# Two fused layers with group norm: the rows of the gather in another order, and the statistics of x1 of the first pair ahead of the second pair

**Profiler page.** The page is one execution under the profiler, slowest core; times in us unless marked ns, Lnnn a source line. Parts: engine busy times, 40 slices in busy tenths (PEclk is TensorE's granted clock), DMA queues, the critical chain, the costliest instruction groups (busy, mean ns, idle before and its releaser), DMA issues.

```text
span 246.4 us, 3941 instructions; the slowest of 8 cores (237.8 to 246.4 us)
## 1 busy us (share of the span) xinstructions
PE 163.0 (66%) x1508; PEld 80.9 (33%) x1508; DVE 159.4 (65%) x388; ACT 111.9 (45%) x145; POOL 41.6 (17%) x48
## 2 busy tenths in 40 slices
PE   0030049997105668996999998575999999689200
PEld 0020025542002224341545643142646544236100
DVE  3978752747984269999738779936387787427300
ACT  2020001994700138577757795465144666546300
POOL 8933700000640011121110001611000000000000
PEclk9999999999955999999999999979799999899955
DMA  5999999994999997598999998999997468597996
GB/s 82 286 320 347 305 311 327 336 325 190 308 299 331 317 337 252 208 305 296 266 312 345 303 321 249 318 310 316 304 345 249 165 151 248 202 257 251 308 332 197
DMA packets 13267, 69.15 MB, mean 281 GB/s; under 512 B 3032, under 2 KB 3160, under 8 KB 13248
## 3 DMA queue, kind: packets, MB, share of 16 engines
q1 hardware_dynamic: 9056, 51.63, 66.2%
q0 software_dynamic: 4032, 17.27, 21.6%
q10 hardware_dynamic: 160, 0.00, 0.0%
HBM read 51.63 MB, written 25.69 MB: 314 GB/s over the span
## 4 chain that ended last, share of the span: by engine, by line
DMA 40%; PE 33%; DVE 8%; issue 4%; ACT 3%; SPq 2%; POOL 2%; another core or an unknown queue 1%; POOLq 0%
DMA shifted<-in_x,index 20%; DMA pairs<-in_x 14%; PE slot L748 10%; PE l_slot L723 10%; PE slot L703 9%; DMA out<-pairs 6%; DVE pairs L617 4%; DVE bn L515 2%; POOL shifted L381 2%; ACT pairs L408 2%; PE slot L723 2%; SPq L319 1%; ACT square_out L397 1%; PE l_slot L724 1%
## 5 line engine op out<-in xcount | busy, mean ns | idle before, releaser
L748 PE MATMUL slot<-pairs,w_plain 64*64 64x448 f32 x200 | 89.0, 573 | 8.2 <-DVE pairs L617 6.7
L749 PE MATMUL slot<-pairs,w_plain 64*64 64x448 f32 x200 | 89.1, 574 | 0.0
L703 PE MATMUL slot<-shifted,w_swapped 64*64 64x448 f32 x200 | 86.3, 556 | 3.1 <-remote 3.0
L704 PE MATMUL slot<-shifted,w_swapped 64*64 64x448 f32 x200 | 86.8, 558 | 0.0
L723 PE MATMUL l_slot<-pairs,w_scaled 64*64 64x448 f32 x200 | 79.1, 568 | 0.7 <-ACT pairs L408 0.7
L724 PE MATMUL l_slot<-pairs,w_scaled 64*64 64x448 f32 x200 | 79.0, 568 | 0.0
L515 DVE BATCH_NORM_STATS2 bn<-pairs 128x6 f32<-128x448 f32 x112 | 61.8, 612 | 5.7 <-DMA pairs<-in_x 5.7
L397 ACT ACTIVATE square_out<-pairs,shift_guess 128x1792 bf16<-128x1792 f32 (+1 forms) x32 | 51.2, 1599 | 25.2 <-DVE pairs L617 24.2
L617 DVE TENSOR_SCALAR_CACHE_REDUCE pairs<-slot,bias 128x896 f32<-128x896 f32 x39 | 44.7, 1145 | 26.0 <-PE slot L704 25.8
L381 POOL DMA_INDIRECT shifted<-in_x,index x28 | 28.0, 998 | 128.0 <-PE slot L704 58.2
L408 ACT ACTIVATE pairs<-l_slot,bias 128x896 f32<-128x896 f32 x39 | 37.8, 994 | 13.7 <-PE l_slot L724 13.7
(11 more groups left out here) (97 smaller groups left out, 163.5 us busy)
## 6 DMA issues: line engine op xcount, KB each, us to landing
pairs<-in_x SPq DMA_DIRECT2D x28, 896.0 KB, 17.0
out<-pairs SPq DMA_DIRECT2D x28, 448.0 KB, 6.6
out<-pairs SPq DMA_DIRECT2D x12, 896.0 KB, 7.4
out<-pairs SPq DMA_DIRECT2D x8, 224.0 KB, 4.8
shifted<-in_x,index POOLq DMA_INDIRECT x28, 24.4
params<-in_parameters SPq DMA_DIRECT2D x2, 119.5 KB, 3.5
offs<-in_offsets ACTq DMA_DIRECT2D x2, 0.5 KB, 2.6
```

Source lines behind the costliest of these rows:

```text
L703: nc.tensor.matmul(into[HIGH, :], weight[LOW, :], piece[LOW, :], start=False, stop=True)
L704: ins = nc.tensor.matmul(into[LOW, :], weight[HIGH, :], piece[HIGH, :], start=False, stop=True)
L748: nc.tensor.matmul(into[LOW, :], weight[LOW, :], piece[LOW, :], start=True, stop=False)
L749: ins = nc.tensor.matmul(into[HIGH, :], weight[HIGH, :], piece[HIGH, :], start=True, stop=False)
```

**Old kernel.**

| what | value |
| --- | --- |
| median of 3 runs | 250.56 us (249.04 to 250.82) |
| the profiled execution: time; span of its slowest core | 248.16 us; 246.4 us |
| spans of the 8 cores | 237.8 to 246.4 us |
| PE, DVE, ACT, POOL busy | 163.0, 159.4, 111.9, 41.6 us |
| DMA | 69.15 MB, mean 281 GB/s |
| chain that ended last | DMA 40%, PE 33%, DVE 8% |

**Reference program.**

```python
def _gn(v, G=32, eps=1e-5):                  # group norm over pairs of channels of one image
    g = v.reshape(B_, G, C_ // G, H_, W_)
    m = jnp.mean(g, axis=(2, 3, 4), keepdims=True)
    s = jnp.var(g, axis=(2, 3, 4), keepdims=True)
    return ((g - m) / jnp.sqrt(s + eps)).reshape(v.shape)

# layer 0: each input channel is shifted by its own (dh, dw), |dh|, |dw| < 3, then 64 -> 64 channels
x = x + _L0_conv_ref(_gn(x), L0_conv_weight, L0_conv_bias, L0_conv_offsets)
# layer 1: a 64 x 64 matrix with 8 entries in each row, applied to every pixel
x = x + _L1_conv_ref(_gn(x), L1_conv_weights)        # x is (64, 64, 112, 112), float32
```

**Change tried.** The rows of the gather (and with them the rows of the weights, statistics and masks that go with it) are permuted inside each 32 partitions: row q·32 + e·4 + b holds channel q·32 + b·8 + e. Two matrix products by a permutation put offsets and weights in this order. The statistics, weights and bias of x1 of pair 0 are computed ahead of the start of pair 1, between the last six pieces of the statistics of pair 1, and no longer during its first groups. Pair 1 is accompanied by seven duos in place of five, from its first chunk on, and pair 2 by five in place of seven.

```diff
-DUOS_AFTER = [(0,) * 7, (0, 0, 1, 1, 1, 1, 1), (1,) * 7, (1,) * 7]
+DUOS_AFTER = [(0,) * 7, (1,) * 7, (0, 0, 1, 1, 1, 1, 1), (1,) * 7]
+QUADRANT, SPREAD = 32, 8
+SPREAD_STEP = QUADRANT // SPREAD
...
-        chains = [("x", 0)]
-        for n in range(1, PAIRS):
+        chains = [("x", 0), ("x1", 0), ("x", 1)]
+        for n in range(2, PAIRS):
...
-        turns = x_turns(0) + x_turns(1)
+        turns = x_turns(0) + [("stats", x1_chain(0)), ("mean", x1_chain(0))] + x_turns(1)
...
+            V.scalar_tensor_tensor(to_other[:], row_channel[:, 1:2], float(PLANE), to_other[:], ALU.mult, ALU.add)
...
+            V.tensor_scalar(by_rows(spread), in_spread_order(params[:, IDENTITY:IDENTITY + P:HALVES]), 1.0, None, ALU.mult)
...
+            V.tensor_scalar(by_rows(spread_mean), in_spread_order(params[:, SAME_GROUP:SAME_GROUP + P:HALVES]),
+                            1 / HALVES, None, ALU.mult)
...
+            then(V.tensor_copy(offs_f[:, 1, :], slots[1][:, 1, 0:2]))
...
                 if n == 0:
-                    next_pieces(1, taken, PIECES)
+
+                    next_pieces(1, taken, PIECES - 6)
+                    x1_moments(0)
+                    next_pieces(1, PIECES - 6, PIECES - 4)
+                    x1_variance(0)
+                    next_pieces(1, PIECES - 4, PIECES - 2)
+                    dve.wait_ge(w1_taken, 1)
+                    x1_weights(0)
+                    next_pieces(1, PIECES - 2, PIECES)
+                    x1_bias(0)
                     x_variance(1)
-                    dve.wait_ge(w1_taken, 1)
                     x_weights(1)
                     edge(1, 0)
...
-                    ins = nc.tensor.matmul(bank[others, SWAPPED_STATS:SWAPPED_STATS + 3], group_mean[rows, :],
+                    ins = nc.tensor.matmul(bank[others, SWAPPED_STATS:SWAPPED_STATS + 3], spread_mean[rows, :],
...
+            for rows in (LOW, HIGH):
+                nc.tensor.matmul(slots[1][rows, 0, 0:C], spread[rows, :], params[rows, W0_ROW:W0_ROW + C],
+                                 start=True, stop=True)
+                ins = nc.tensor.matmul(slots[1][rows, 1, 0:2], spread[rows, :], offs_f[rows, 0, :], start=True, stop=True)
...
                 if n == 0:
+                    x1_group_stats(0)
+                    x1_mean_product(0)
                     x_group_stats(1)
```

More of the change, by code:

```diff
@@ L103, in build @@
         group_mean = sb("group_mean", [P, C])
+        spread_mean = sb("spread_mean", [P, C])
+        spread = sb("spread", [P, C])
         group_share = sb("group_share", [P, C])
@@ L124, in build @@
         offs = sb("offs", [P, 2], i32)
-        offs_f = sb("offs_f", [P, 2])
-        flat_shift = sb("flat_shift", [P, 1])
-        unmoved = sb("unmoved", [P, 1])
+        offs_f = sb("offs_f", [P, 2, 2])
+        flat_shift = sb("flat_shift", [P, 2])
+        unmoved = sb("unmoved", [P, 2])
+        row = sb("row", [P, 1], i32)
+        row_parts = sb("row_parts", [P, 3], i32)
+        row_channel = sb("row_channel", [P, 2])
         to_other = sb("to_other", [P, 1])
@@ L141, in build @@
         params_loaded, offsets_loaded = sem("params_loaded"), sem("offsets_loaded")
+        spread_ready, spread_done = sem("spread_ready"), sem("spread_done")
         matrices_ready, w1_spread, w1_placed = sem("matrices_ready"), sem("w1_spread"), sem("w1_placed")
@@ L242, in x_turns @@
             return [("stats", x_chain(n)), ("mean", x_chain(n))]
-        turns = x_turns(0) + x_turns(1)
+        turns = x_turns(0) + [("stats", x1_chain(0)), ("mean", x1_chain(0))] + x_turns(1)
         for n in range(1, PAIRS):
             for g in range(GROUPS):
-                if g == 2:
+                if n > 1 and g == 2:
                     turns.append(("stats", x1_chain(n - 1)))
-                if g == 4:
+                if n > 1 and g == 4:
                     turns.append(("mean", x1_chain(n - 1)))
@@ L363, in _ @@
         def _(pool):
-            nc.gpsimd.iota(start[:], [[CHUNK, CHUNKS]], base=HALO, channel_multiplier=PLANE).then_inc(starts_ready, 1)
+            nc.gpsimd.iota(row[:], [[0, 1]], base=0, channel_multiplier=1).then_inc(starts_ready, 1)
+            nc.gpsimd.iota(start[:], [[CHUNK, CHUNKS]], base=HALO, channel_multiplier=0).then_inc(starts_ready, 1)
             for j in range(CHUNKS):
@@ L439, in _ @@
                         layer0(g)
-                    if g == 2 and n > 0:
+                    if g == 2 and n > 1:
                         x1_root(n - 1)
@@ L459, in _ @@
                     square(0, GROUPS - 1, GROUPS)
+                    x1_root(0)
                     x_root(1)
@@ L484, in _ @@
             V.memset(x1_sums[:, :, 1, SQUARES:], 0.0)
-            dve.wait_ge(offsets_loaded, 32)
-            then(V.tensor_copy(offs_f[:], offs[:]))
-            then(V.scalar_tensor_tensor(flat_shift[:], offs_f[:, 0:1], float(W), offs_f[:, 1:2], ALU.mult, ALU.add))
+            dve.wait_ge(starts_ready, 1)
+            V.tensor_scalar(row_parts[:, 0:1], row[:], SPREAD_STEP - 1, None, ALU.bitwise_and)
+            V.tensor_scalar(row_parts[:, 1:2], row[:], P - QUADRANT, None, ALU.bitwise_and)
@@ new lines, in _ @@
+            then(V.tensor_scalar(row_parts[:, 2:3], row[:], QUADRANT - SPREAD_STEP, None, ALU.bitwise_and))
+            then(V.scalar_tensor_tensor(row_channel[:, 0:1], row_parts[:, 0:1], float(SPREAD), row_parts[:, 1:2],
+                                        ALU.mult, ALU.add))
+            then(V.scalar_tensor_tensor(row_channel[:, 1:2], row_parts[:, 2:3], 1 / SPREAD_STEP, row_channel[:, 0:1],
+                                        ALU.mult, ALU.add))
+            V.scalar_tensor_tensor(to_other[:], row_channel[:, 1:2], float(PLANE), to_other[:], ALU.mult, ALU.add)
@@ new lines, in in_spread_order, with by_rows @@
+            def in_spread_order(t):
+                return t.rearrange("p (q b e) -> p q e b", q=C // QUADRANT, e=SPREAD)
+            def by_rows(t):
+                return t[:].rearrange("p (q e b) -> p q e b", q=C // QUADRANT, e=SPREAD)
+            dve.wait_ge(params_loaded, 32)
+            V.tensor_scalar(by_rows(spread), in_spread_order(params[:, IDENTITY:IDENTITY + P:HALVES]), 1.0, None, ALU.mult)
+            dve.wait_ge(offsets_loaded, 32)
+            V.tensor_copy(offs_f[:, 0, :], offs[:]).then_inc(spread_ready, 1)
@@ new lines, in _ @@
+            V.tensor_scalar(identity[:], params[:, IDENTITY:IDENTITY + P:HALVES], 1.0, None, ALU.mult)
+            V.tensor_scalar(group_mean[:], params[:, SAME_GROUP:SAME_GROUP + P:HALVES], 1 / HALVES, None, ALU.mult)
+            V.tensor_scalar(by_rows(spread_mean), in_spread_order(params[:, SAME_GROUP:SAME_GROUP + P:HALVES]),
+                            1 / HALVES, None, ALU.mult)
+            V.tensor_scalar(group_share[:], params[:, SAME_GROUP:SAME_GROUP + P:HALVES], 1 / (HALVES * PLANE), None,
+                            ALU.mult).then_inc(matrices_ready, 1)
@@ L488, in _ @@
+            dve.wait_ge(spread_done, 1)
+            then(V.tensor_copy(offs_f[:, 1, :], slots[1][:, 1, 0:2]))
+            then(V.scalar_tensor_tensor(flat_shift[:], offs_f[:, :, 0], float(W), offs_f[:, :, 1], ALU.mult, ALU.add))
             then(V.tensor_scalar(unmoved[:], flat_shift[:], 0.0, None, ALU.is_equal))
-            then(V.scalar_tensor_tensor(gather_shift[:], unmoved[:], SKIPPED, flat_shift[:], ALU.mult, ALU.add))
+            then(V.scalar_tensor_tensor(gather_shift[:], unmoved[:, 1:2], SKIPPED, flat_shift[:, 1:2],
+                                        ALU.mult, ALU.add))
@@ L490, in _ @@
             then(V.tensor_tensor(gather_shift[:], gather_shift[:], to_other[:], ALU.add))
-            dve.wait_ge(starts_ready, 1)
+            dve.wait_ge(starts_ready, 2)
             for n in range(PAIRS):
@@ L494, in _ @@
                                 ALU.add, ALU.add).then_inc(index_ready, 1)
[L496 to L500, removed]
             for side in range(2):
@@ L505, in _ @@
                     past, op = ((0.0, ALU.is_lt), (float(PAD - 1), ALU.is_gt))[side]
[L506 to L510, removed]
+                    V.tensor_scalar(row_mask[:, side, k:k + 1], offs_f[:, 1, 0:1], float(k), past, ALU.add, op)
+                    V.tensor_scalar(col_mask[:, side, k:k + 1], offs_f[:, 1, 1:2], float(k), past, ALU.add, op)
+            V.tensor_scalar(w0_unmoved[:], params[:, W0_ROW:W0_ROW + C], unmoved[:, 0:1], None, ALU.mult)
+            w0_spread = slots[1][:, 0, 0:C]
+            then(V.tensor_scalar(w0_moved[:], w0_spread, unmoved[:, 1:2], None, ALU.mult))
+            then(V.tensor_tensor(w0_moved[:], w0_spread, w0_moved[:], ALU.subtract))
             def piece_stats(n, k):
@@ L650, in _ @@
                         edge(n, g // CHUNK_GROUPS + 2)
-                    if n > 0:
+                    if n > 1:
                         if g == 0:
@@ L834, in x1_mean_product @@
                 ins.then_inc(mean_ready, 1)
+            pe.wait_ge(spread_ready, 1)
+            pe.wait_ge(params_loaded, 32)
```

(6 more changed lines are left out.)

**After the run.** Faster: a run takes 3.4% less time than it did.

The changed kernel takes 242.09 us (median; 240.02 to 249.22) beside 249.8 us of the kernel before on the same chip: ratio 0.9658, 95% interval 0.9589 to 0.9728, so by the ratio about 8.5 us less. Measured again with the last group of experiments it took 240.57 us beside 246.84 us, ratio 0.9723 (0.9631 to 0.9814), about 6.8 us less.

What follows compares the result with a forecast made beforehand. The prediction took the kernel to be held by transfers over the first 90 us and again in the middle. Its terms, 2 + 3 + 2 - 1 = 6 us saved, gave 244.5 us, with a range of 237 to 251.5 us.

Steps and rivals of the forecast that it cites:

- The term of the order: Gathers: scattering the 21 unmoved channels takes up to 6 us off a gather; counted 2 us, as total bytes stay.
- the argument that the DMA share: Gathers: total bytes stay and the share is already near one, so only 2 us of up to 6 us was counted.
- the assumption that a block of eight neighbouring rows shares an engine: Gathers: if neighbouring rows share one DMA engine, the fullest block of eight drops from 8 moved rows to 6.
- the gather of 25.26 us: Chain of waits, pair 1: taken as its last gather; the new order shortens it by up to a quarter, 6 us.
- The term of the two duos: Pair 0's first two duos fill TensorE's waits for a gather, and busy pair 2 loses that work: 3 us gained.
- The term of earlier stores and loads: Pair 0's last stores and pair 3's loads no longer wait for pair 2: 2 us counted of 31 us.
- The price of the chain of x1 at the boundary: Boundary before pair 1, with 8 us of TensorE idle time: the chain of x1 costs about 1 us.
- The rival: Pair 0's stores slow pair 1's gathers, boundary chain delays its weights 4 us: 253.5 us; chance of slower by over 1% 0.11.

**Why the prediction was right in size and wrong in its parts.**

The forecast was 244.5 us, 6 us faster; the kernel took 242.09 us, 8.5 us faster by the ratio 0.9658, and 6.8 us by the ratio 0.9723 when it was measured again. Direction and range hold. The sum was 2 us for the new order of rows, 3 us for two duos moved into idle time of TensorE (a duo is layer 1 of two groups of pixels, placed between the groups of layer 0 of a later pair), 2 us for earlier stores and loads, less 1 us for the chain of x1 at the boundary, that is, for computing the statistics and weights of x1 of pair 0 ahead of pair 1. The first term was far too small, and the second and third did not come; that the errors nearly cancel is luck.

**Main cause: the order of the gathered rows balances the 16 DMA engines.** A row that the gather really fetches is called moved; 86 of 128 are. The count of an engine goes by this pattern: eight engines serve the 64 rows of each image, engine i the rows 4i to 4i+3 and 32+4i to 35+4i. The old order puts the 21 unmoved channels, whose rows are skipped, together at both ends; the fullest engine then has 8 moved rows of each gather where an even share is 5.4, and the new order has at most 6. With the new order alone (chain of x1 and duos as before) the kernel took 240.51 us beside 247.1 us, ratio 0.9762 (0.9628 to 0.9896); with the new schedule alone (rows in the old order), 246.47 us, ratio 0.9949 (0.9903 to 0.9995). Two more orders, both with the old schedule, show that it is the balance by this pattern and not the permutation as such: one with at most 6 rows on an engine took 240.09 us beside 246.84 us, one with 8 rows on eight of the engines took 248.43 us beside the same 246.84 us. An order with at most 7, with the new schedule, took 242.12 us beside 247.1 us; the times do not tell it from the balanced orders, but its first seven gathers ended at 50.3 us, between theirs and the old order's.

**The term of the order was mis-sized: 2 us counted, 6.6 us measured** (247.1 − 240.51; 5.9 us by the ratio, with an interval from 2.6 to 9.2 us). Two things were wrong in it. The first was the argument that the DMA share, the mean busy share of the core's 16 DMA engines, is already near one. It is near one from 22 to 54 us and from 68 to 82 us, but from 54 to 68 us it was 0.77 and from 97 to 122 us 0.80, and over 54 to 122 us it was 0.86; with the order alone it is 0.97 over these 68 us, with the same bytes. The reading is that the full engines still had gathered rows to move while others had run dry; the views give only the mean over the engines, so this is argued from the counts. The DMA's unused time from 54 to 148 us is 9.3 us on core 4 before and 2.3 us with the order alone. That the difference, 7.0 us, is about the gain is partly luck: the changed kernel has 5.5 us unused when it takes 240.57 us. The second was the assumption that a block of eight neighbouring rows shares an engine. It gave the right counts, 8 before and 6 after, by chance. The prediction also took the gather of 25.26 us on the chain of waits for the last of pair 1; its issue at 66.85 us is the fourth of seven, from 62.96 to 70.73 us. The size of the effect on the gathers was guessed well all the same: up to 6 us for that gather, and the last gathered row of pair 1 landed 5.8 us sooner with the order alone (87.2 us after the first load packet of a pair, median of the cores, where it was 93.0 us), that of pair 0 7.4 us sooner (46.7 and 54.1 us).

**The term of the two duos, 3 us, did not come.** They did move: with the order already balanced the new schedule started the first store at 87.62 us in place of 95.50 us, and in the old order at 90.03 us in place of 103.17 us. That TensorE is busy for 9.90 us from 68 to 82 us, where it was 5.86 us, comes mostly from the order: it is 9.51 us with the order alone and 6.91 us with the schedule alone. But the chain of waits does not get shorter for it, as it passes through the loads of pair 3 and through the stores that they wait for. The changed kernel with five duos beside pair 1 took 241.55 us, with seven 240.57 us on another chip, both within their spreads.

**The term of earlier stores and loads, 2 us, did not come either.** The loads of pair 3 wait for the stores of pair 0 in the order of one queue. The earlier stores run against the gathers of pair 2: a single store took 21.84 us on the chain, where it was 14.32 us before and 11.98 us with the order alone, and that queue's waits for stores rose from 9.5 us with the order alone to 31.7 us. The last three loads of pair 3 were issued from 130.03 us in the changed kernel and from 130.96 us with the order alone, and its first gather started at 144.69 and 144.72 us. With the schedule alone the DMA share rose from 0.80 to 0.98 between 97 and 122 us and fell from 1.01 to 0.76 between 122 and 148 us, so the unused time was only moved. With only the two duos put back, so that the first store starts at 96.13 us, those waits fell to 11.0 us, the last gathered row of pair 2 landed at 122.1 us in place of 131.9 us, and the kernel took 241.55 us, no less and no more than before within the spread. So the earlier stores do slow the gathers of pair 2 and themselves, and bring nothing on balance; that it is the bandwidth they compete for is read from the traces.

**The price of the chain of x1 at the boundary, 1 us, can't be seen.** With the old order it is inside a schedule that took 0.5% less than before (ratio 0.9949, 0.9903 to 0.9995); with the balanced order the new schedule took 240.57 us, and the old one with another balanced order 240.09 us, on the same chip. The rival, that pair 0's stores would take bandwidth from pair 1's gathers and make the kernel slower (253.5 us), did not come about: counted from the first load packet, the last gathered row of pair 1 landed at 90.1 and 87.6 us in the two profiles of the changed kernel and at 87.2 us with the order alone, so those gathers lost 2.9 us at most. Stores did compete, mainly with the gathers of pair 2.

What stays open: whether the new schedule costs or gives some tenths of a per cent on the balanced gather, as the two times differ by less than either spreads. The order alone was not run beside the first measurement of the change, so it is also open whether the 8.5 us there hold something that the 6.8 us of the second do not.

**What to carry to other kernels.**

When a transfer skips some rows, count the rows that each DMA engine really moves, and place the skipped ones so that the counts are even; the bytes need not change, and here 6 in place of 8 rows on the fullest engine were worth 6.6 us of 247. Read the mean DMA share by stage: a share under one right behind a batch of gathers, while the kernel waits for transfers, is a reason to count. It is no proof: with the counts even the changed kernel still shows 0.79 from 122 to 148 us in one of its two profiles, and in the old order the new schedule shows 0.98 from 97 to 122 us. A schedule that issues stores earlier gains only if the last load behind them starts earlier too, so look at that load before counting the stores.

**What the runs showed of the hardware.**

How long the gathers take follows the pattern of four rows at a distance of 32 (rows 4i to 4i+3 and 32+4i to 35+4i of each 64 on one engine) also where rows are skipped by the bounds check: with the counts evened by this pattern the kernel took 240.09 us although eight neighbouring rows were all moved; with the counts evened over eight neighbours, and not by this pattern, it took 248.43 us. The seven gathers of the first pair ended 53.1 to 54.1 us after the first load packet of a pair with 8 rows on the fullest engine, 50.3 us with 7, and 46.7 to 48.8 us with 6. The gathers' queue has 4,032 packets before and after, 144 for each of 28 gathers: 86 of 7,168 bytes, which are the moved rows, and 58 of 4 bytes, where 42 rows are skipped. A skipped row so seems to leave a small packet; which of the 58 belong to skipped rows the trace does not tell. On core 4 of the kernel before the times of the small ones add up to 15 us, those of the large ones to 835 us.
